# Two cross-attention layers: batch 0's table stored earlier, two weight loads held back, and the slots of all engines reordered

## The edit

SyncE issues the store of batch 0's table behind the load of w1v, and no longer behind all other loads; w1k and w1o are issued only when the gather of batch 0 has landed. The split of w1o on ScalarE follows `out_high` of batch 0 instead of `squares1`. The slots of all five engines are listed in another order, and TURNS follows TensorE's. GpSimd's, VectorE's and ScalarE's lists are cut here to the places that are spoken of.

```diff
--- before.py
+++ after.py
@@ -33,8 +33,8 @@
 
 FIRST_SLOT, LAST_SLOT = -1, NB + 1
 
-TURNS = [("w0", -2, 1), ("q_3", -1, 0), ("oT", 0, 1), ("oW", 0, 1), ("v_0", 0, 0), ("xT", 0, 0), ("v_1", 0,
-         1), ("q_0", 0, 0), ("q_1", 0, 1), ("w1", -1, 0), ("q_2", 0, 1)]
+TURNS = [("v_0", 0, 1), ("q_3", -1, 0), ("oT", 0, 1), ("oW", 0, 1), ("xT", 0, 0), ("v_1", 0, 1), ("q_0", 0,
+         0), ("q_1", 0, 1), ("w1", -1, 0), ("q_2", 0, 1), ("w0", -1, 1)]
 BANK = {name: bank for name, _, bank in TURNS}
 
 
@@ -239,9 +239,6 @@
                 wait(sp, kv_done, 1, c, 1)
                 wait_near(sp, c - 2, u)
                 sp.dma_start(kv_table[u][PAD:PAD + CTX, :], kv0[:, :]).then_inc(kv_out[u], 16)
-                if first(c):
-                    sp.wait_ge(small_split, 4)
-                    load_weight(w1o_stage, w1o, w1o_in)
 
             sp.dma_start(gamma[:, :, :], gammas).then_inc(gamma_in, 16)
             load(0, 0)
@@ -253,10 +250,14 @@
                 sp.dma_start(kv_table[u][0:PAD, :], zeros[0:PAD, 0:2 * D]).then_inc(pads_out, 16)
                 sp.dma_start(kv_table[u][PAD + CTX:ROWS, :], zeros[0:PAD, 0:2 * D]).then_inc(pads_out, 16)
             load_weight(w1v_stage, w1v, w1v_in)
+            store_kv(0, 0)
             load_weight(small_stage[3], w0oT, small_in[3])
             load_weight(w1q_stage, w1q, w1q_in)
+            load(1, 1)
+            wait_near(sp, 0, 0)
             load_weight(w1k_sb[:, :, :], w1k, w1k_in)
-            load(1, 1)
+            sp.wait_ge(small_split, 4)
+            load_weight(w1o_stage, w1o, w1o_in)
 
             def store(batch):
                 wait(sp, y_done, 2, batch, 2)
@@ -274,12 +275,13 @@
 
             def slot(s, u, kind):
                 live = lambda stage: 0 <= kind - stage < NB
-                if live(-1):
-                    store_kv(s + 1, 1 - u)
-                if live(2):
-                    store(s - 2)
+                later = lambda stage: 1 <= kind - stage < NB
                 if 0 <= kind - 0 < NB - 2:
                     next_inputs(s, u)
+                if live(2):
+                    store(s - 2)
+                if later(-2):
+                    store_kv(s + 2, u)
 
             slots(sp, slot)
             sp.wait_ge(y_out, 16 * NB)
...
@@ -432,6 +433,8 @@
                 wait(act, pe_q, 4, c - 1, 4)
                 act.activation(oT_hi[:, :, :].rearrange("p a n -> p (a n)"), turn_ps[BANK["oT"]][:, :],
                                ACT.Copy).then_inc(oT_hi_done, 1)
+                if first(c):
+                    w1o_high()
 
             def squares1(c, u):
                 wait(act, x1_done, 1, c, 1)
@@ -439,8 +442,6 @@
                 for t in range(TT):
                     last = act.activation(junk[:, 3 + t, :], x1[u][:, t, :], ACT.Square, scale=ROOT, accum_out=ms1[:, t:t + 1])
                 last.then_inc(ms1_done, 1)
-                if first(c):
-                    w1o_high()
 
             def normed1(c, u):
                 wait(act, rs1_done, 1, c, 1)
@@ -535,64 +536,66 @@
...
                 if live(2):
                     pT_copy(s - 2, 6)
-                if live(1):
-                    exponentials(s - 1, 0)
                 if later(-1):
                     squares(s + 1, 1 - u)
+                if live(1):
+                    exponentials(s - 1, 0)
                 if live(2):
                     c_high(s - 2, 2)
...
@@ -770,90 +773,88 @@
...
-                if live(1):
-                    x1T_low(s - 1)
-                if live(2):
-                    maxima(s - 2, 7)
-                if live(0):
-                    key_products0(s, u, 0)
...
                     maxima(s - 2, 6)
+                    maxima(s - 2, 7)
+                if live(0):
+                    key_products0(s, u, 0)
                 if live(1):
                     x1T_low(s - 1)
...
@@ -1024,51 +1025,49 @@
             def slot(s, u, kind):
                 live = lambda stage: 0 <= kind - stage < NB
                 if live(2):
-                    mix(s - 2, u, 3)
-                    output(s - 2, 0, 0, s, kind)
-                if live(1):
-                    scores(s - 1, 3)
+                    output(s - 2, 0, 1, s, kind)
+                    output(s - 2, 1, 2, s, kind)
                 if live(-1):
                     layer0_kv(s + 1, 1 - u)
                 if live(2):
-                    output(s - 2, 0, 1, s, kind)
-                    output(s - 2, 1, 2, s, kind)
                     output(s - 2, 0, 2, s, kind)
                 if live(1):
                     probs_transposed(s - 1, 1)
+                    scores(s - 1, 4)
                 if live(2):
                     output(s - 2, 0, 3, s, kind)
                 if live(1):
-                    scores(s - 1, 4)
+                    probs_transposed(s - 1, 2)
                 if live(2):
                     output(s - 2, 1, 3, s, kind)
                 if live(1):
+                    scores(s - 1, 5)
+                if live(0):
+                    values(s, u, 0, s, kind)
+                if live(1):
+                    queries(s - 1, 3, s, kind)
+                if live(0):
+                    out_transposed(s, s, kind)
+                if live(1):
                     mix(s - 1, 1 - u, 0)
-                    queries(s - 1, 3, s, kind)
-                    scores(s - 1, 5)
-                if live(0):
-                    out_transposed(s, s, kind)
-                if live(1):
-                    probs_transposed(s - 1, 2)
-                if live(0):
-                    keys(s, u, 1)
-                    out_product(s, s, kind)
-                if live(1):
                     probs_transposed(s - 1, 3)
                     scores(s - 1, 6)
                 if live(0):
-                    values(s, u, 0, s, kind)
+                    out_product(s, s, kind)
+                if live(1):
+                    scores(s - 1, 7)
                 if live(-1):
                     layer0_q(s + 1)
-                if live(1):
-                    scores(s - 1, 7)
+                if live(0):
+                    keys(s, u, 1)
+                if live(1):
+                    mix(s - 1, 1 - u, 1)
+                if live(0):
+                    x1_transposed(s, s, kind)
+                    values(s, u, 1, s, kind)
+                if live(1):
                     probs_transposed(s - 1, 4)
                 if live(0):
-                    x1_transposed(s, s, kind)
-                if live(1):
-                    mix(s - 1, 1 - u, 1)
-                if live(0):
-                    values(s, u, 1, s, kind)
                     queries(s, 0, s, kind)
                 if live(1):
                     probs_transposed(s - 1, 5)
@@ -1076,22 +1075,28 @@
                     queries(s, 1, s, kind)
                     scores(s, 0)
                 if live(1):
-                    output(s - 1, 1, 0, s, kind)
-                if live(0):
-                    scores(s, 1)
-                if live(1):
                     probs_transposed(s - 1, 6)
                     mix(s - 1, 1 - u, 2)
+                if live(0):
+                    scores(s, 1)
+                if live(1):
+                    output(s - 1, 1, 0, s, kind)
                     probs_transposed(s - 1, 7)
+                if live(0):
+                    queries(s, 2, s, kind)
+                    scores(s, 2)
+                if live(1):
+                    output(s - 1, 1, 1, s, kind)
                 if live(-1):
                     keys(s + 1, 1 - u, 0)
-                if live(0):
-                    queries(s, 2, s, kind)
-                    scores(s, 2)
-                if live(1):
-                    output(s - 1, 1, 1, s, kind)
+                if live(1):
+                    mix(s - 1, 1 - u, 3)
                 if live(0):
                     probs_transposed(s, 0)
+                if live(1):
+                    output(s - 1, 0, 0, s, kind)
+                if live(0):
+                    scores(s, 3)
 
             slots(pe, slot)
```

More of the change, by code:

```diff
@@ L276, in slot @@
                 live = lambda stage: 0 <= kind - stage < NB
-                if live(-1):
-                    store_kv(s + 1, 1 - u)
+                later = lambda stage: 1 <= kind - stage < NB
+                if 0 <= kind - 0 < NB - 2:
+                    next_inputs(s, u)
                 if live(2):
                     store(s - 2)
-                if 0 <= kind - 0 < NB - 2:
-                    next_inputs(s, u)
+                if later(-2):
+                    store_kv(s + 2, u)
             slots(sp, slot)
@@ L363, in slot @@
                 later = lambda stage: 1 <= kind - stage < NB
+                if later(0):
+                    split_ctxT(s, u)
+                if live(2):
+                    normalise(s - 2, 0)
+                if later(0):
+                    root0(s, u)
+                if live(2):
+                    normalise(s - 2, 1)
+                    normalise(s - 2, 2)
```

(176 more changed lines are left out.)

## The program it belongs to

```
# layer 0 (16 heads of 16)
q = rmsnorm(x, gamma_q) @ Wq.T;  kn = rmsnorm(ctx, gamma_kv)
k, v = kn @ Wk.T, kn @ Wv.T
w = square(relu(q . k / 4)), kept where |context row - index of the token| <= 1
x = x + ((w / max(sum(w), 1e-6)) @ v) @ Wo.T
# layer 1 (16 heads of 64)
q = (x * rsqrt(mean(x^2) + 1e-6) * norm_w) @ wq;  k, v = ctx @ wk, ctx @ wv
x = x + (softmax(q . k) @ v) @ wo
```

## Where the time went without the edit

| what | value |
|---|---|
| profiled execution: its time | 1215.14 us |
| profiled execution: its span | 1213.3 us |
| TensorE (PE) busy | 1177.7 us, 97% of the span, 9280 matmuls |
| ScalarE (ACT) busy | 912.9 us, 75% |
| VectorE (DVE) busy | 828.3 us, 68% |
| GpSimd (POOL) busy | 500.6 us, 41% |
| TensorE in 40 slices of 30.3 us, tenths busy | 2, 7, then 37 slices of 9, then 8 |
| TensorE, 0 to 30 us / 30 to 60 us | 8.60 us / 22.38 us busy |
| TensorE, 98 to 600 us | 502.00 us busy |

### Its profile

One profiled execution on the slowest core, in us unless ns is written; L12 is line 12 of the kernel. 1 busy time (PEld: TensorE's weight loads), 2 busy tenths in 40 slices (PEclk: granted clock), 3 DMA queues, 4 the chain that ended last, 5 costly groups with the idle time before them and its releaser, 6 DMA issues.

```text
span 1213.3 us, 26800 instructions
## 1 busy us (share of the span) xinstructions
PE 1177.7 (97%) x9280; PEld 1056.5 (87%) x9280; DVE 828.3 (68%) x1618; ACT 912.9 (75%) x3309; POOL 500.6 (41%) x554
## 2 busy tenths in 40 slices
PE   2799999999999999999999999999999999999998
PEld 2689898999898999988899988899989899989886
DVE  5776677766677766677766676766776766766753
ACT  4487777877777877777877777877777877777775
POOL 2454443443443443433543533543533443434422
PEclk8899999999999999999999999999999999999999
DMA  8222212232212233212232212333212232212200
GB/s 286 86 87 95 95 43 64 85 96 96 91 42 67 87 95 96 94 31 73 90 96 95 84 37 73 94 96 95 77 38 78 96 96 95 78 36 79 70 9 18
DMA packets 56059, 98.24 MB, mean 81 GB/s; under 512 B 12652, under 2 KB 43116, under 8 KB 55928
## 3 DMA queue, kind: packets, MB, share of 16 engines
q0 software_dynamic: 9216, 50.34, 12.7%
q1 hardware_dynamic: 46168, 45.69, 11.8%
q10 hardware_dynamic: 544, 0.52, 0.1%
HBM read 80.25 MB, written 16.28 MB: 80 GB/s over the span
## 4 chain that ended last, share of the span: by engine, by line
PE 94%; DVE 1%; issue 1%; ACT 1%; DMA 1%; POOL 0%; POOLq 0%; ACTq 0%
PE turn_ps L877 27%; PE turn_ps L1017 15%; PE score_ps L877 14%; PE c_ps L1001 11%; PE pT_ps L988 9%; PE g_ps L943 9%; PE g_ps L877 7%; PE turn_ps L905 2%; DMA near<-kv_table,row_now 1%; DVE prod L625 0%; ACT probs L484 0%; DVE s L631 0%; POOL probs L349 0%; DVE prod L662 0%; ACT o L449 0%
## 5 line engine op out<-in xcount | busy, mean ns | idle before, releaser
L349 POOL TENSOR_TENSOR probs<-probs,rsum 128x480 f32<-128x480 f32 x256 | 294.3, 1154 | 583.0 <-DVE rsum L720 580.1
L484 ACT ACTIVATE probs<-score_ps,neg_max 128x120 f32<-128x120 f32 x1024 | 355.6, 370 | 3.2 <-DVE neg_max L716 2.3
L494 ACT ACTIVATE pT_sb<-pT_ps 120x512 f32<-120x512 f32 x256 | 154.3, 603 | 103.6 <-PE pT_ps L988 103.6
L484 ACT ACTIVATION_READ_ACCUMULATOR probs<-score_ps,neg_max 128x1 f32 x1024 | 222.4, 217 | 0.0
L716 DVE TENSOR_REDUCE neg_max<-score_ps 128x4 f32<-128x480 f32 x256 | 164.5, 643 | 11.8 <-PE score_ps L877 10.8
L988 PE MATMUL pT_ps<-ident,probs 128*120 128x128 f32 x1024 | 155.3, 274 | 2.1 <-ACT pT_sb L494 1.1
L877 PE MATMUL turn_ps<-x1T_hi,w1q_hi 128*128 128x256 f32 x512 | 152.9, 299 | 0.1
L1017 PE MATMUL turn_ps<-w1o_hi,c_hi 128*128 128x256 f32 x512 | 149.2, 291 | 0.0
L877 PE MATMUL score_ps<-k_hi,q_hi 128*128 128x240 f32 x512 | 143.5, 280 | 1.4 <-ACT probs L484 1.0
L877 PE MATMUL turn_ps<-x1T_hi,w1q_lo 128*128 128x256 f32 x512 | 144.5, 282 | 0.0
L877 PE MATMUL turn_ps<-x1T_lo,w1q_hi 128*128 128x256 f32 x512 | 144.2, 282 | 0.0
(11 more groups left out here) (103 smaller groups left out, 2936.6 us busy)
## 6 DMA issues: line engine op xcount, KB each, us to landing
xT_in<-in_xT SPq DMA_DIRECT2D x32, 256.0 KB, 4.3
x_in<-in_x SPq DMA_DIRECT2D x32, 256.0 KB, 4.6
out<-y SPq DMA_DIRECT2D x32, 256.0 KB, 2.2
kv_table<-kv SPq DMA_DIRECT2D x32, 240.0 KB, 2.4
ctxT_in<-in_ctxT SPq DMA_DIRECT2D x32, 120.0 KB, 4.5
ctx_in<-in_ctx SPq DMA_DIRECT2D x32, 120.0 KB, 5.1
v_sb<-in_w1v SPq DMA_DIRECT2D x1, 1024.0 KB, 5.1
near<-in_w1q SPq DMA_DIRECT2D x1, 1024.0 KB, 7.4
```

What stands on the lines that cost most here:

```text
L349: pool.tensor_tensor(p, p, rsum[:, g % 4, :].unsqueeze(2).broadcast_to([P, HG, CTX]), ALU.mult).then_inc(norm_done, 1)
L484: last = act.activation(probs[g % 4][:, h, :], score_ps[g % 2][:, h * CTX:(h + 1) * CTX], ACT.Exp, bias=neg_max[:, g % 4, h:h + 1], accum_ ...
L494: act.activation(pT_sb[0:CTX, hg % 2, :, t * P:(t + 1) * P], pT_ps[0:CTX, :].rearrange("p (h n) -> p h n", h=HG), ACT.Copy).then_inc(pT_do ...
```

## Expected

The prediction took TensorE to bound the kernel, busy for all 502.00 us between 98 and 600 us. It summed 1215.3 - 3 (start) - 2 (steady slots) = 1210.3 us, between 1206 and 1214.8.

## Timing with the edit

Run time stayed within half a per cent, up by 0.18%.

The changed kernel takes 1217.0 us (median of 16 runs, 1216.15 to 1220.64); beside it the kernel before takes 1215.4 us (median of 16 runs, 1213.56 to 1216.77). The ratio is 1.0018, with an interval from 1.0011 to 1.0025: slower by about 2 us.

The account below looks back on a forecast made before the run.

Parts of the forecast that it names:

- The start gains about 3 us, 2.7 of them from the earlier store of batch 0's table.: Start: earlier store and gather let batch 0's products begin near 26 instead of 28.74 us; 3 us counted in all.
- Moving w1o's split out of batch 0's residual chain gives perhaps another microsecond.: Start, batch 0's residual chain: perhaps 1 us gained, of which batch 1's gather may take back some.
- The new order of the lists costs nothing at the start.: Start: no cost of the reordered lists was counted there; lost slack was considered only in the steady slots.
- The held-back w1k lands near 28.5 us, before TensorE needs its result.: Start, weight loads: w1k, issued behind batch 0's gather, should land near 28.5 us, before TensorE needs its result.
- The slots gain about 2 us, because fewer split products stand directly behind a mix.: Steady slots: one product instead of three behind mixes saves 0.10 us a slot, some 3 us over 32; 2 counted.
- the feared loss of slack: Steady slots: lost slack stalls TensorE 0.3 us in each of 32, giving about 1222 us; chance of slower 0.14.
- The tail is unchanged.: Tail, at the end of the kernel: expected unchanged, with no gain or loss counted.

## Review

### Why the prediction was wrong

The main cause of the slower kernel is one call in VectorE's new list: in slot 1 the low part of batch 0's transposed x1 (`x1T_low`), which the first queries need, stands behind the first layer-0 product of batch 1 (`key_products0`), and that product takes 3.15 us instead of 0.96 because GpSimd's low part of w1o (4.54 us) runs beside it. TensorE waits 3.00 us for `x1T_low` and then starts the queries at a granted clock of 0.65 (mean from 52 to 56 us). With that one call put back in that one slot the kernel took 1214.0 us, 0.15% less than before the change (0.06% to 0.24%), instead of 1217.0, 0.18% more. With the order of work alone, all loads as before, it took 1217.8 us, 0.19% more than before (0.10% to 0.28%): the loss belongs to the order and not to the loads. With the new order kept and GpSimd's pass moved ahead instead, the product took 0.96 us and the kernel 1215.4 us, 0.03% less than before (0.12% less to 0.06% more).

Point by point:

- *The start gains about 3 us, 2.7 of them from the earlier store of batch 0's table.* This step failed: its price for the loads was too high. Batch 0's rows came at 27.63 us instead of the 26 that were forecast and 28.74 before. The forecast had the rows behind the split of w1q, which ended at 26.6 us, near the 26 foreseen; but the gather, forecast for 23 to 24, landed only at 27.6 and so set the time. It did start 4.2 us earlier, but SyncE's wait left the queues empty for 2.4 us, and w1q and the second inputs then moved together with the gather, which took 9.23 us behind its last issue instead of 6.50. The 1.1 us that were left did not reach layer 0's output either, which VectorE finished at 38.0 us as before: in the new list the cast of the next x (0.42 us) stands ahead of its sums, and the first sum (`prod<-prod`) runs beside GpSimd's low part of that x (`xT_lo`) and takes 1.38 us instead of 0.43. With the new loads alone under the old order the kernel took 1214.8 us, 0.10% less than before (0.01% to 0.19%): about 1 us at most, not 3, and its trace does not show it at the start, where the first queries of batch 1 come at 80.2 us against 79.8.
- *Moving w1o's split out of batch 0's residual chain gives perhaps another microsecond.* This held in itself: from the start of the residual on VectorE to ScalarE's normed x1 it takes 2.75 us instead of 3.82. But the residual came 1.3 us later (44.65 us against 43.35), because the transposes of layer 0's output start at 40.10 us instead of 38.02, behind a `values` product and the copy of its result in the new list. So `x1T_high` ended at 49.7 us, no earlier than before (49.5).
- *The new order of the lists costs nothing at the start.* The forecast put no number to this, and this was the step that turned the sign. It moved the pieces of the start as if each engine's list kept its sequence there, and looked for lost slack in the steady slots alone. The diff showed `x1T_low` behind the products of the next batch, and the timeline before showed a product of 2.13 us instead of 0.96 just behind `x1T_low`, under the same long GpSimd pass. The first queries of batch 1 came 4.4 us later (84.2 us against 79.8), and moving the one call gave back 3.3 of it.
- *The held-back w1k lands near 28.5 us, before TensorE needs its result.* It landed at 32.5, since the gather ended later. TensorE's first `keys` stand ahead of batch 1's key and value product, which came at 36.0 us instead of 33.9. With w1k not held back it came at 33.7, yet the queries moved by only 0.5 us: the product still ended when GpSimd's pass did. That kernel took 1216.6 us, 0.03% more than before (0.06% less to 0.12% more); whether it is faster than the change by more than the 0.5 us that the queries moved stays open.
- *The slots gain about 2 us, because fewer split products stand directly behind a mix.* This held in size: 28 slots took 1020.6 us instead of 1022.2, with TensorE idle for 0.2 us of them at most, so the feared loss of slack did not stall it. In the kernel with `x1T_low` put back the 28 slots took 1020.2 us. That the products behind a mix are the reason was not tried by itself; the forecast's 0.10 us a slot would be 2.8 us over 28 slots, so the 2 that were counted lay nearer.
- *The tail is unchanged.* In the profiled execution it took 1.3 us more at a lower granted clock (0.81 against 1.00 from 1205 to 1210 us). In the kernel with `x1T_low` put back it was 20.2 us against 20.3 before. Of the six profiles with the new order three have a lower clock in the tail, of the two with the old order neither; whether the new order makes it likelier stays open.

Some 1.1 us of the loss at the start is left when `x1T_low` is put back (first queries of batch 1 at 80.9 us against 79.8). It shows as waits of TensorE between the first queries of batch 0 and those of batch 1: 2.90 us in that kernel (1.42 and 0.67 for `q_lo`, 0.39 for probabilities from GpSimd, 0.42 for `o` from VectorE) against 1.45 before. Putting `q_low` back as well did not remove it (80.8 us, 2.79 us of waits); which of the other calls would stays open.

### What to carry to other kernels

When the lists of all engines are reordered, walk the first slots by themselves: there a call for the next batch has a real wait or a one-off long pass beside it, and whatever stands behind it on the same engine waits too. A list of calls that costs nothing in steady slots (0.06 us less per slot here) can lose more in the fill than all slots give back. Before pricing an earlier transfer, add up the bytes that must land by then: a gather that starts 4.2 us earlier but shares the queues with the loads that it overtook came 1.1 us earlier. Then follow the gain down the lists behind it: here the 1.1 us was gone 10 us later, in a sum on VectorE that the new order put beside a GpSimd pass.

### What the runs showed of the hardware

VectorE's product of two operands in SBUF makes almost no headway beside GpSimd's 4.5 us subtraction of two operands in SBUF. In the seven profiles where the two meet (before, after and five experiments) the product ends 0.81 to 0.82 us after GpSimd's pass does, whenever it began: after 1.38, 2.13, 2.24, 2.26, 3.15, 3.56 and 3.57 us of its own, where 0.96 is its time alone; GpSimd's pass takes 4.54 to 4.58 us in all of them and in the profile where it meets no product. `x1T_low`, which reads one operand from PSUM, takes 0.69 us in the midst of the same pass. The Trainium skill has this rule (SBUF — State Buffer, "Who interferes with whom"): a VectorE instruction with two SBUF inputs contends with a GpSimd instruction that reads SBUF, and the one that comes second is blocked rather than slowed. The traces agree with it for the one that starts second, with the numbers above. They show it the other way round as well: in the changed kernel GpSimd's `xT_lo`, started at 33.83 us under a product that began at 33.66, takes 1.92 us, and 1.27 where it was made for batch 0.
